# Layer 3's convolution inputs by block transposes, and a reordered front and gate stage, in a four-layer fused kernel

## The edit

Front: six warm-up products for ten, the first merge product ahead of the attention logits and one more ahead of the attention's placing; the pack with the mixing weights is loaded ahead of the second merge pack, which is split in two, and the identity and adapter numbers become a pack of their own. Gates: GpSimd sums the weight chunks first and makes the low part of A2 and layer 2's mixing matrix only when the first half's gates are done; the sum for A2 has a product and a copy of its own, ahead of the convolution. Layer 3: VectorE turns 32x32 blocks straight from the residual into windows of 32 positions for each batch entry and group, ScalarE and VectorE copy the edge columns between partition quarters, GpSimd clears the outer ends; the weights of the bands come replicated by quarter and group (196 KB in a DMA of their own), and the transposes back take one batch entry each. On TensorE the mixing of the second half and its low-rank products stand around and behind the first convolution and ahead of the transposes back, and the first three up products of the first half ahead of the second convolution.

```diff
 SECOND, SECOND_W = columns(
-    ("in_tile", T), ("place", P), ("cw", 2 * C), ("cw_group", 2 * G), ("cw_pick", QP), ("fside", G))
-MIX_A, MIX_A_W = columns(("mask", NB), ("bk0", MK), ("bk2", MK), ("wk0", C * MK), ("ident", P), ("adapter", 1),
-                         ("in_row", T))
+    ("in_tile", T), ("place", P), ("cw1", C), ("cw3", C), ("cw_group", G), ("cw_pick", QP), ("fside1", G), ("fside3", 1))
+MIX_A, MIX_A_W = columns(("mask", NB), ("bk0", MK), ("bk2", MK), ("wk0", C * MK), ("in_row", T))
+TURN_PACK, TURN_PACK_W = columns(("ident", P), ("adapter", 1))
 MIX_B, MIX_B_W = columns(("wk2", C * MK), ("lower", E1 * E1))
 MERGE, MERGE_W = columns(("Bf0", D), ("A0", D), ("Bf1", D), ("A1", D))
 LATER, LATER_W = columns(("bias0", S), ("bias2", S), ("outb", S), ("interb", FK), ("A1", S * NF1), ("A2", S * R2),
-                         ("band", 2 * SHIFTS * QP))
+                         ("band1", SHIFTS * QP))
+BAND3_W = SHIFTS * G * QP
-WARM = 10
+WARM = 6
...
         conv = merge[:, 0:S * ROWS].rearrange("p (j r) -> p j r", j=S)
+        win3 = merge[:, 0:HB * G * (QP + 2)].rearrange("p (n m) -> p n m", m=QP + 2)
+        conv_pre1 = conv_pre[:].rearrange("p h (q g m) -> p h q g m", q=HT, g=G)
+        conv_pre3 = conv_pre[:].rearrange("p h (b m) -> p h b m", b=HB)
...
@@ -347,8 +362,10 @@
             load("merge0", merge[:, 0:MERGE["A0"].start + 2 * P])
             load("merge0b", merge[:, MERGE["A0"].start + 2 * P:MERGE["A0"].stop])
             load("second", second[:])
-            load("merge1", merge[:, MERGE["Bf1"].start:])
             load("mix_a", mix_a[:])
+            load("merge1", merge[:, MERGE["Bf1"].start:MERGE["A1"].start + 2 * P])
+            load("merge1b", merge[:, MERGE["A1"].start + 2 * P:])
+            load("turn_pack", turn_pack[:])
             for n in range(2):
                 load(f"xr{n}", rows_all[:, 2 * n * ROWS:2 * (n + 1) * ROWS])
                 load_w0(n)
@@ -358,6 +375,7 @@
             load("mix_b", mix_b[:])
             load_piece(W2)
             load("lora", lora[:])
+            load("band3", band3_pack[:])
...
+            pool.wait_ge(loaded["second"], 16)
+            nc.gpsimd.tensor_copy(
+                cw3_tiled[:].rearrange("p (g s o) -> p g s o", g=G, s=S),
+                second[:, SECOND["cw3"]].rearrange("p (g o) -> p g o", g=G).unsqueeze(2)
+                .to_broadcast([P, G, S, CG])).then_inc(cw3_ready, 1)
             pool.wait_ge(mix_ready, 1)
             pool.wait_ge(w0_lo, S)
+            pool.wait_ge(cw3_ready, 1)
             pool.wait_ge(loaded["mix_b"], 16)
             mixing_products(nc.gpsimd, 1, mix_b[:, MIX_B["wk2"]]).then_inc(prod2_ready, 1)
             piece_low(W2)
             small_low(LORAS, *small_loras)
-            small_low(A2S, *small_a2)
-            pool.wait_ge(agg2_ready, 1)
-            mixing_matrix(nc.gpsimd, 2).then_inc(mix2_ready, 1)
             a2 = later[:, LATER["A2"]].rearrange("p (s f) -> p s f", s=S)
+            pool.wait_ge(loaded["later"], 16)
+            pool.wait_ge(small_split, LORAS)
             for q in range(1, S):
                 last = nc.gpsimd.tensor_tensor(a2_sum[:], a2[:, 0] if q == 1 else a2_sum[:], a2[:, q], ALU.add)
                 if q < S - 1:
@@ -426,9 +451,20 @@
                     link(last)
             last.then_inc(w2_summed, 1)
             pool.wait_ge(gated_done, 1)
+            small_low(A2S, *small_a2)
+            pool.wait_ge(agg2_ready, 1)
+            mixing_matrix(nc.gpsimd, 2).then_inc(mix2_ready, 1)
             piece_low(up_piece(0))
-            pool.wait_ge(midT_lo, HALVES)
-            for n in range(down_piece(0), PIECES):
+            pool.wait_ge(feat_done, HALVES)
+            pool.wait_ge(piece_split, up_piece(0))
+            for n, (part, end) in enumerate(((0, 0), (NB - 1, QP + 1))):
+                nc.gpsimd.memset(win3[part * QP:(part + 1) * QP, :, end:end + 1], 0.0).then_inc(ends_filled, 1)
+                pool.wait_ge(ends_filled, n + 1)
+            pool.wait_ge(edge_after, 1)
+            piece_low(down_piece(0))
+            pool.wait_ge(edge_after, HALVES)
+            for n in range(up_piece(1), PIECES):
                 piece_low(n)
...
@@ -446,9 +482,11 @@
             def do_context():
+                pe.wait_ge(cw3_ready, 1)
+                product(psum[:, PB + 1, P + G * T:P + G * T + B], cw3_tiled[:], condT)
                 pe.wait_ge(ctx_grouped, 1)
                 for j in range(NB):
-                    last = product(psum[j * QP:(j + 1) * QP, PB + 1, P:P + 2 * G * T]
+                    last = product(psum[j * QP:(j + 1) * QP, PB + 1, P:P + G * T]
                                    .rearrange("p (n q) -> p n q", q=T), second[:, SECOND["cw_pick"]],
                                    ctx_group[:].rearrange("p n (q j) -> p n q j", j=NB)[:, :, :, j])
                 last.then_inc(ctx_done, 1)
@@ -468,8 +506,8 @@
                 pe.wait_ge(loaded[f"merge{e}"], 16)
                 pe.wait_ge(bf0_scaled if e == 0 else bf1_scaled, 1)
                 for q in chunks:
-                    if e == 0 and q == 2:
-                        pe.wait_ge(loaded["merge0b"], 16)
+                    if q == 2:
+                        pe.wait_ge(loaded[f"merge{e}b"], 16)
                     last = product(psum[:, PC + q, :], rank_in[e][:, tile(q)], rank_out[e], e == 0, e == ER - 1)
...
@@ -481,19 +519,20 @@
             keep_warm(2)
             pe.wait_ge(h_gelu, 1)
             hidden_layer(1, lambda s: h0[:, s, :])
+            merge_rank(0, range(1))
             do_attention()
-            merge_rank(0, range(1))
             pe.wait_ge(loaded["second"], 16)
-            product(psum[0:2 * C, PB + 1, 0:B], second[:, SECOND["cw"]], condT).then_inc(ctx_made, 1)
-            merge_rank(0, range(1, 2))
+            product(psum[0:C, PB + 1, 0:B], second[:, SECOND["cw1"]], condT).then_inc(ctx_made, 1)
+            merge_rank(0, range(1, 3))
             pe.wait_ge(att_ready, 1)
             product(psum[:, PB, 0:T * 2 * MK], second[0:B, SECOND["place"]],
                     att_tiles[:].rearrange("p t n k -> p (t n k)")).then_inc(att_placed, 1)
             do_context()
-            merge_rank(0, range(2, S))
+            merge_rank(0, range(3, S))
             merge_rank(1, range(S))
+            pe.wait_ge(loaded["turn_pack"], 16)
             pe.wait_ge(bias_split, 1)
-            pe.wait_ge(ctx_kept, 1)
+            pe.wait_ge(ctx_kept, 2)
             product(psum[:, PB + 1, 0:P], aggb_pad[:].rearrange("p l i f -> p (l i f)"), ident)\
                 .then_inc(bias_turned, 1)
...
@@ -518,35 +557,57 @@
                         if k == S - 1 and n == 2 and s % 2:
                             last.then_inc(z0_done, 1)
-            def do_turn(layer, h):
-                pe.wait_ge((x1_done, x3_done)[layer], S * (h + 1))
+            def do_turn(h):
+                pe.wait_ge(x1_done, S * (h + 1))
                 for b in range(h * HB, (h + 1) * HB):
-                    last = nc.tensor.transpose(win_ps(layer, b // NB)[:, b % NB, :],
+                    last = nc.tensor.transpose(win_ps(b // NB)[:, b % NB, :],
                                                res[:, b].rearrange("p g s c -> p (g s c)"), ident)
                     if b % NB == NB - 1:
                         last.then_inc(turned, 1)
-            def do_conv(layer, h):
-                pe.wait_ge(win_kept, T * layer + HT * (h + 1))
+            def do_conv1(h):
+                pe.wait_ge(win_kept, HT * (h + 1))
                 for d in range(SHIFTS):
                     for j in range(NB):
                         for g in range(G):
                             at, to = slice(g * QP, (g + 1) * QP), slice(j * QP, (j + 1) * QP)
-                            last = product(conv_ps(layer, h)[to, g, :].rearrange("p (q m) -> p q m", q=HT),
-                                           band[at, layer, d, :],
+                            last = product(conv1_ps(h)[to, g, :].rearrange("p (q m) -> p q m", q=HT), band1[at, d, :],
                                            win[at, h * HB:(h + 1) * HB, d:d + P]
                                            .rearrange("p (q j) m -> p q j m", j=NB)[:, :, j],
                                            d == 0, d == SHIFTS - 1)
                 last.then_inc(convolved, 1)
-            def do_back(layer, q):
-                pe.wait_ge(conv_based, T * layer + HT * (q // HT + 1) if layer and q >= HT else T * layer + q + 1)
-                to = back_ps(layer, q).rearrange("p s (j g c) -> p j s g c", j=NB, g=G)
+            def do_conv3(h):
+                pe.wait_ge(ends_filled, 2)
+                pe.wait_ge(blocks_turned, h + 1)
+                pe.wait_ge(edge_before, h + 1)
+                pe.wait_ge(edge_after, h + 1)
+                for d in range(SHIFTS):
+                    for g in range(G):
+                        for i in range(NB):
+                            at, to = slice(i * QP, (i + 1) * QP), slice(g * QP, (g + 1) * QP)
```

(227 more changed lines are left out.)

20 lines of the change are left out of this document (12 added, 8 removed).

## What the kernel has to compute

```python
def cond_0_2(x, embedding, W0, b0, W1, b1, W2, b2, weight, bias_k):
    h = gelu(embedding @ W0 + b0); h = gelu(h @ W1 + b1)
    att = softmax(h @ W2 + b2)                                    # [b, 8]
    agg_w, agg_b = einsum('bk,koi->boi', att, weight[..., 0]), att @ bias_k
    return einsum('boi,bih->boh', agg_w, x) + agg_b[:, :, None]   # x: [b, 32, 512]

def cond_1_3(x, c, weight, c_weight, bias):                       # 32 channels in 4 groups, width 9, padding 4
    out = conv_general_dilated(x, weight, window_strides=(1,), padding=[(4, 4)], feature_group_count=4)
    return out + (c @ c_weight.T)[:, :, None] + bias[None, :, None]

def ffn_1(x, router_w, A, B):                                     # 4 low-rank experts, the top two by logit
    gates = softmax(only_top_2(x @ router_w.T))
    return einsum('te,teo->to', gates, deltas(x, A, B)) * 4.0

def ffn_3(x, inter_w, inter_b, output_w, output_b):
    return gelu(x @ inter_w + inter_b) @ output_w + output_b      # 512 -> 2048 -> 512

x = x + ffn_0(cond_0_2(x, cond_128, ...))
x = x + ffn_1(cond_1_3(x, cond_128, ..., fside))
x = x + ffn_2(cond_0_2(x, cond_128, ...))
x = x + ffn_3(cond_1_3(x, cond_128, ..., fside))
```

## Where the time went without the edit

| | |
|---|---|
| time, median of 3 runs | 172.96 us (172.46 to 173.17) |
| the profiled execution: its own time; its span on the slowest core | 172.49 us; 170.7 us |
| spans of the eight cores | 169.5 to 170.7 us |
| granted TensorE clock, mean of each core | 0.990 to 0.998 of full speed |
| TensorE matmuls (PE) busy | 162.5 us, 95% |
| TensorE weight loads (PEld), beside the matmuls | 138.9 us, 81% |
| VectorE (DVE), ScalarE (ACT), GpSimd (POOL) busy | 66.3, 67.4, 58.9 us |
| chain that ended last | PE 91%, DVE 3%, ACT 2% |

### Profiler output for the unedited kernel

One profiled execution on the slowest core, in us unless ns is written; L12 is line 12 of the kernel. 1 busy time (PEld: TensorE's weight loads), 2 busy tenths in 40 slices (PEclk: granted clock), 3 DMA queues, 4 the chain that ended last, 5 costly groups with the idle time before them and its releaser, 6 DMA issues.

```text
span 170.7 us, 3091 instructions; the slowest of 8 cores (169.5 to 170.7 us)
## 1 busy us (share of the span) xinstructions
PE 162.5 (95%) x1299; PEld 138.9 (81%) x1299; DVE 66.3 (39%) x143; ACT 67.4 (39%) x123; POOL 58.9 (34%) x60
## 2 busy tenths in 40 slices
PE   7899999998899999999999999999999999999990
PEld 7745999796799999897898888888888888888870
DVE  1366896067886971560533211101110111101360
ACT  3330545733392723172287073451733523320300
POOL 5000009996830000099319156091470820000000
PEclk9999999999999999999999999999999999999998
DMA  5999988100607000005430511505100000000046
GB/s 179 172 316 315 299 317 217 52 6 12 234 4 248 0 4 0 4 2 182 175 142 0 204 42 15 230 0 184 65 0 0 0 0 4 0 0 0 0 123 123
DMA packets 4253, 16.51 MB, mean 97 GB/s; under 512 B 528, under 2 KB 1296, under 8 KB 3088
## 3 DMA queue, kind: packets, MB, share of 16 engines
q1 hardware_dynamic: 3888, 15.93, 29.3%
q10 hardware_dynamic: 352, 0.40, 1.1%
HBM read 15.27 MB, written 1.05 MB: 96 GB/s over the span
## 4 chain that ended last, share of the span: by engine, by line
PE 91%; DVE 3%; ACT 2%; issue 1%; POOL 0%; ACTq 0%; DVEq 0%; POOLq 0%
PE psum L437 88%; PE psum L525 2%; PE psum L549 1%; DVE not_below L1048 1%; ACT turned_hi L811 1%; ACT turned_hi L823 1%; ACT merge_pack L798 1%; ACT h L764 1%; DVE residual L1073 0%; DVE not_below L1046 0%; PE psum L583 0%; DVE rows L1181 0%; DVE gated L1061 0%; POOL ones L381 0%; DVE above L1051 0%
## 5 line engine op out<-in xcount | busy, mean ns | idle before, releaser
L404 POOL TENSOR_TENSOR piece_lo<-piece_raw,piece_hi 128x512 fp32r<-128x512 f32 x36 | 45.8, 1305 | 55.4 <-ACT piece_hi L794 31.5
L1159 DVE TENSOR_TENSOR hidden_lo<-scratch,hidden_hi 128x512 fp32r<-128x512 f32 x16 | 12.4, 774 | 63.0 <-ACT hidden_hi L900 63.0
L895 ACT ACTIVATE scratch<-psum,later_pack 128x512 f32<-128x512 f32 x16 | 11.0, 689 | 43.7 <-PE psum L437 43.6
L437 PE MATMUL psum<-hidden_hi,piece_lo 128*128 128x512 f32 (+1 forms) x66 | 25.3, 383 | 0.0
L437 PE MATMUL psum<-hidden_hi,piece_hi 128*128 128x512 f32 (+1 forms) x66 | 25.3, 383 | 0.0
L437 PE MATMUL psum<-hidden_lo,piece_hi 128*128 128x512 f32 (+1 forms) x66 | 25.2, 383 | 0.0
L437 PE MATMUL psum<-turned_hi,piece_hi 128*128 128x256 f32 (+1 forms) x112 | 23.3, 330 | 0.3 <-ACT turned_hi L823 0.3
L437 PE MATMUL psum<-turned_lo,piece_hi 128*128 128x256 f32 (+1 forms) x112 | 23.5, 332 | 0.0
L437 PE MATMUL psum<-turned_hi,piece_lo 128*128 128x256 f32 (+1 forms) x112 | 23.2, 329 | 0.0
L794 ACT CAST piece_hi<-piece_raw 128x512 fp32r<-128x512 f32 x36 | 19.8, 621 | 2.1 <-DMA piece_raw<-in_pieces 2.1
L437 PEld LDWEIGHTS psum<-turned_lo,piece_hi 128*128 128x128 f32 x112 | 17.7, 189 | 2.7 <-issue 0.8
(11 more groups left out here) (141 smaller groups left out, 205.3 us busy)
## 6 DMA issues: line engine op xcount, KB each, us to landing
piece_raw<-in_pieces SPq DMA_DIRECT2D x9, 1024.0 KB, 4.8
rows<-in_xr SPq DMA_DIRECT2D x2, 512.0 KB, 10.0
piece_raw<-in_w SPq DMA_DIRECT2D x2, 512.0 KB, 10.2
residual<-in_x SPq DMA_DIRECT2D x2, 512.0 KB, 12.6
merge_pack<-in_merge SPq DMA_DIRECT2D x1, 512.0 KB, 7.1
lora_pack<-in_lora SPq DMA_DIRECT2D x1, 512.0 KB, 16.5
out<-rows SPq DMA_DIRECT2D x2, 256.0 KB, 2.8
merge_pack<-in_merge SPq DMA_DIRECT2D x1, 384.0 KB, 3.5
```

Source lines behind the costliest of these rows:

```text
L404: last = nc.gpsimd.tensor_tensor(part["lo"], raw[:, n % RAW_SLOTS, q], part["hi"].bitcast(F32), ALU.subtract)
L437: return nc.tensor.matmul(dst, lhsT, rhs, start=start, stop=stop)
L895: nc.scalar.activation(hidden[:, f % 2], up_ps(f), ACT.Gelu_apprx_tanh, bias=later[:, LATER["interb"]][:, f:f + 1]).then_inc(gelu, 1)
L1159: nc.vector.tensor_tensor(hid["lo"][:, slot], hidden[:, f % 2], hid["hi"][:, slot].bitcast(F32), ALU.subtract).then_inc(hid_lo, 1)
```

## Forecast, written ahead of the run

TensorE was taken to bound the kernel, busy 162.5 of 170.7 us. Front 0.9, gates 0.5 and layer 3 0.3 sum to 1.7 us gained, so 171.3 us, range 169.6 to 173.0.

## Timing with the edit

Change in run time: +0.85%.

| | before | after |
|---|---|---|
| time, median | 172.78 us (lowest 172.42) | 174.16 us (173.41 to 174.97) |
| ratio to before, 95% interval | | 1.0085 [1.0061, 1.0108] |
| profiled execution: its own time; slowest span | 172.49 us; 170.7 us | 174.97 us; 173.2 us |
| spans of the eight cores | 169.5 to 170.7 us | 168.1 to 173.2 us |

What follows compares the result with a forecast made beforehand.

Steps and rivals of the forecast that it cites:

- the step that failed: Front: warm-up products hold TensorE's first layer until 5.43, VectorE uses the first pack at 4.73; four fewer give about 0.6 us.
- Front, 0.9 us forecast: Front: four fewer warm-ups and the filled gelu wait make 1.2 us, counted as 0.9 because VectorE's chain starts only 0.4 earlier.
- The 0.59 us: Front: TensorE idles 0.59 us for the gelu, which one merge product will now fill.
- Gates, 0.5 us forecast: Gates: TensorE's 0.6 us wait for gates that ran beside GpSimd work; putting that work behind them gains 0.5 us.
- Layer 3, 0.3 us forecast: Layer 3: two runs of eight transposes go, less covering work moved ahead; block transposes and edge copies hide; 0.3 us gained.
- The bare latency foreseen in the first half: Layer 3, first half: low-rank products move ahead of the transposes back, leaving about 0.9 us bare, which eats the 0.9 gained.
- 0.4 forecast: Layer 3, second half: 0.48 us of covering up products now stand ahead of the convolution, so 0.4 us of gain is left.
- my strongest way to a slower kernel: Layer 3: block transpose and six edge copies take several us, not 1 to 1.5; both convolutions wait; time near 174 us.

## Review

### Why the prediction was wrong

**The main cause, which the prediction lacked: with six warm-up products TensorE does the merge products at half its rate on most cores.** The prediction read the warm-ups (products of ones, issued before any data has landed) as a delay only: they hold TensorE's first layer until 5.43 us, VectorE uses the first pack at 4.73, so four fewer give back 0.6 us. That is the step that failed: nothing was set against it for the products behind, above all the merge products (layer 0's low-rank product, sixteen matmuls of 512 columns). In the changed kernel the warm-ups end at 3.9 us, and on six of eight cores the first merge product (two matmuls of 512 columns) takes 2.05 us instead of the 1.1 of before; a seventh has 1.31, and 3.25 instead of 1.98 for the next four matmuls. The array is at 1.2 instead of 2.4 GHz, on the slowest core until about 13.5 us: its merge matmuls are 0.86 us apart instead of 0.43, and on the seventh core, where they are 0.85 us apart, the granted clock is 0.50. The kernel's time is that of its slowest core: its mixing of x starts at 19.4 us instead of 16.7. At the full rate its merge products up to there would have taken 2.75 us less (2.05 and 3.78 us against 1.10 and 1.98), so by this estimate it would have started at 16.6.

Both directions show it. With ten warm-ups and all else of the change the kernel took 171.77 us, 0.9974 [0.9955, 0.9992] of before, against 1.0085 with six. With six warm-ups as the only edit the kernel before took 176.13 us, 1.0206 [1.0178, 1.0234]. So the shorter warm-up turns a change worth −0.3% into one of +0.85%; the reordered loads and layer 3 are not what makes it slower.

That fewer warm-ups cost the full rate is shown; why is not. It is not the wait for the first pack that the shorter warm-up lays open: two of the six slow cores begin the first layer at 3.7 us without such a wait, the core that waits longest for it (0.64 us) does its first layer at the full rate, and with eight warm-ups no core waits, yet three are at half the rate.

The Trainium skill's page "TensorE: Matmul & The Clock Gate", section "What's actually happening", has the 1.2 GHz as the default state, and says that activity releases it. The trace agrees in the two rates, 0.86 us between merge matmuls against 0.43 before, and in that more warm-ups bring the higher one. The granted clock of the profile is a poor witness: it stays at 1.00 on the cores that have not been at the full rate yet, and shows the 0.50 only on cores that had been.

**Front, 0.9 us forecast, counted of 0.6 us for the warm-ups and 0.59 us for filling TensorE's wait for a gelu: 2.7 us lost on the slowest core.** The 0.6 us was too small where the rate holds: VectorE's first use of the pack isn't its arrival. One core keeps the full rate with six warm-ups; there TensorE starts the first layer at 3.73 us, VectorE uses the pack only at 4.49, and the mixing starts at 14.8 us instead of 16.5 on the same core before. That is more than forecast, and the kernel has nothing of it, because the others lose. The 0.59 us is had in part. One merge product now fills the wait for the gelu, but it stands ahead of the attention logits, and so these wait for the merge pack's DMA and its scaling. With ten warm-ups the way from the second hidden layer's product to the mixing is 9.31 us where the pack is there in time, and up to 10.04 where it isn't (TensorE waits up to 0.6 us for it); before it was 9.9 on seven cores of eight. The start of the mixing is then at 15.8 to 16.4 us against 15.7 to 16.7. The slowest core gains 0.2 us.

**Gates, 0.5 us forecast: won and lost again.** TensorE no longer waits for the gates, and their transposes start 0.65 us earlier behind the mixing. Before, the wait was 0.6 us on five cores and 0.87 to 1.15 on three. One of these three is the core whose last matmul starts latest, at 166.65 us; with ten warm-ups the latest such start is 165.98. Of this 0.7 us the front makes 0.2 and the longer wait some 0.5, which is how I read the 0.3% that the change gains with ten warm-ups; no run shows it apart. On the median core this is lost again: GpSimd's low parts (the subtractions that split a weight) are shifted by the work put behind the gates and now stand beside VectorE's second subtraction of layer 2's input. Timeline of one core after:

```profile
42.31 5.91 POOL L422 TENSOR_TENSOR piece_lo<-piece_raw,piece_hi 128x512 fp32r<-128x512 f32 x4
...
45.59 1.49 DVE L1175 TENSOR_TENSOR turned_lo<-residual,turned_hi 128x512 fp32r<-128x512 f32 x1 [0.20 <-ACT turned_hi L878]
...
47.14 0.53 PE L473 MATMUL psum<-piece_hi,turned_lo 128*128 128x280 f32 x2 [0.49 <-DVE turned_lo L1175]
```

The subtraction takes 1.49 us instead of 0.69, TensorE waits 0.49 us for it, and the stretch to the second feature products is 0.67 us longer. With GpSimd held back until the subtraction was done, it took 0.69 us and the 0.67 us came back; but the next stretch grew by 1.9 us, for the same reason at another place: two bias additions of VectorE took 2.92 us beside GpSimd instead of 1.67. "SBUF — State Buffer" of the Trainium skill, section "Who interferes with whom", states that a VectorE instruction with two SBUF inputs contends with a GpSimd instruction that reads SBUF; here the same subtraction at 1.49 and 0.69 us agrees.

**Layer 3, 0.3 us forecast: 0.0 measured, its reasons mostly right.** The prediction set the two runs of eight transposes that go, 0.9 us each, against the covering work that had moved ahead of the convolution or of the transposes back. The bare latency foreseen in the first half is there: TensorE waits 0.82 us, ahead of the first up product, for ScalarE's copies (0.9 forecast); the stretch from the second feature products to the first up product is 0.23 us longer (24.87 against 24.64), no change forecast. In the second half the stretches up to the first down product gain 0.25 and lose 0.06 us, together 0.2 (0.4 forecast). The block transpose took 1.25 us and the six edge copies behind it 0.78 us on two engines, from start to end 2.1 us where 1 to 1.5 were assumed for all; TensorE goes on with its products meanwhile and starts both convolutions without a wait. That it would take several us and hold up the convolutions was my strongest way to a slower kernel, near 174 us; the time came out there for another cause.

### What to carry to other kernels

Warm-up products are not idle filler that may be trimmed to the moment where they seem to delay something. Here it wasn't enough that the first real product followed them at once: eight were followed without a wait on every core and left three at half rate, while with ten all eight cores did the merge products at the full rate, in the profile of each of the three kernels that had ten. Judge them by the durations of the next large matmuls on every core, not on one. A kernel whose time is its slowest core pays for a state that only some cores fall into. When work of GpSimd is moved off a critical stretch, look at which two-input VectorE instructions it lands beside; here two shifts in a row only moved the loss.

### What the runs showed of the hardware

- The rate of TensorE's array can differ by a factor of two between cores of one execution, with the granted clock at 1.00 on both: merge matmuls 0.86 us apart on core 1, and the two of the first merge product in 1.10 us on core 2. The first pack's arrival doesn't decide it alone: two cores of the profiled execution after (2 and 6) both issue the first layer's products at 3.7 us, and the first merge product takes 1.10 us on the one and 2.04 on the other. What does wasn't settled.
- The rate can be seen to fall again with only short waits between: in the kernel before with six warm-ups, core 6 had products at the short durations at 4.73 to 5.94 us, waited 0.59 us and was at half the rate from 7.34, with a granted clock of 0.50 from 8 to 17 us. The changed kernel's core 7 did much the same (short durations from 4.57, a wait of 0.69 us, then 1.31 us for the first merge product and 3.25 us for the next four merge matmuls, which take 1.98 at the full rate; granted clock 0.50 from 8 to 11 us).
- A core that keeps the full rate with six warm-ups is the fastest of all: its mixing starts at 14.8 us, 1.4 us ahead of the median before. The shorter warm-up pays there, on one core of eight.
- The pace of the warm-ups differs by core too: twelve matmuls take 2.93 us on every core, twenty 3.84 to 4.63 us before.
